# Positions of four tiles loaded into the residual buffer and added by VectorE, segment rows of full height

## The diff under test

The positions of tiles 0 to 3 are loaded straight into `h_all`, two tiles at a time, the second load behind the first, which is waited for; the query and key weights are asked for after that wait. TensorE places only the segment rows of these two pairs; the identity matmul of positions is gone for them and stays for tiles 4 to 7. VectorE adds the segment sum from PSUM to the positions (word `e`, new) and then, in a second instruction, the token rows. The one-hot matrix, its transpose and the block-diagonal segment rows have 128 rows where they had 12, the rest zeros, with one more memset. ScalarE copies the second half of the transposed one-hot matrix (word `i`), which VectorE copied before. The written order of work is a new one all through; the words of PLAN are left out below. In START the two `d` ahead of the first `p` are gone and others stand after it, and `d` occurs once in PLAN where it occurred four times.

```diff
@@ -93,65 +93,65 @@
 START = """
-i d d p0 p1 K0 K1 T0 t0 t1 d P02 N0 T1 N1 t2 d A0 A1 B0 B1 t3 q0 A2 P22 q1 A3 B2 N2 N3 r0 q2 q3 r1 S02 n0 r2 B3 n1 v0
-u0 C0 z0 r3 u1 C1 v1 S22 w0 C2 D0 n2 z1 z2 w1 u2 C3 p2 T2 k0 n3 u3 D1 z3 v2 w2 v3 D2 E0 D3 p3 s
+i p0 e0 d T0 p1 d t0 d t1 K0 K1 e1 P02 A0 A1 N0 N1 B0 q0 T1 t2 q1 t3 B1 A2 A3 B2 P22 N2 q2 N3 r0 u0 r1 S02 v0 q3 B3 C0
+n0 n1 d r2 u1 C1 z0 v1 w0 C2 r3 S22 z1 n2 z2 n3 D0 w1 u2 k0 d p2 D1 u3 C3 T2 z3 D2 v2 D3
 """
 PLAN = """
...
 """
 TAIL = """
-Y0 G6 F7 Y2 G7 H6 H7 d d l2 d m62 Y4 I6 I7 y0 y2 d X20 X21 y4 X22 X23 b2 X24 X25 g2 x202 x222 d d d x242 Y6 y6
+G6 G7 H6 H7 d l2 m62 Y2 Y4 b1 d I6 I7 X20 X21 d y0 g2 y2 b2 x202 x222 y4 X22 X23 X24 d X25 d x242 Y6 y6 d
 """
 PE_JOBS = "ABCDEFGHIXYW"
@@ -283,14 +283,14 @@
         ident_b = sb("ident_b", [P, P], BF16)
         idx_in, idx = sb("idx_in", [P, 2, TB], I32), sb("idx", [P, TB], I32)
-        idx_f, hot = sb("idx_f", [P, 2, TB]), sb("hot", [P, TB, KINDS])
+        idx_f, hot = sb("idx_f", [P, 2, TB]), sb("hot", [P, 2, P])
         gelu_f = gelu_0[:].rearrange("p j n -> p (j n)")
         aa1_in, aa2_in = gelu_f[:, 0:C], gelu_f[:, C:C + HID]
         rows_f = gelu_1[:].rearrange("p j n -> p (j n)")
-        seg_rows = rows_f[0:TH * KINDS, 2 * P:2 * P + TH * C].rearrange("k (t c) -> k t c", c=C)
-        hotT = rows_f[0:TH * KINDS, 0:2 * P].rearrange("k (h p) -> k h p", p=P)
+        seg_rows = rows_f[:, 2 * P:2 * P + TH * C].rearrange("k (t c) -> k t c", c=C)
+        hotT = rows_f[:, 0:2 * P].rearrange("k (h p) -> k h p", p=P)
         tok_rows = o_nat
         ps_s = ctx.enter_context(nc.psum_tensor("ps_s", [P, GH, NQ], F32))
@@ -300,12 +300,12 @@
         idx_loaded, seg_loaded, rows_loaded = (sem(n) for n in ("idx_loaded", "seg_loaded", "rows_loaded"))
         wqk_loaded, wv_loaded, wp_loaded, scales_loaded, w1_loaded, w2_loaded = (
             sem(n) for n in ("wqk_loaded", "wv_loaded", "wp_loaded", "scales_loaded", "w1_loaded", "w2_loaded"))
-        pos_loaded = [sem(f"pos_loaded{i}") for i in range(2)]
+        pos_loaded = [sem(f"pos_loaded{i}") for i in range(3)]
         tok_gathered = [sem(f"tok_gathered{t}") for t in range(TB)]
-        hot_ready, hot_mm, hot_copied, seg_mm, cen_mm = (
-            sem(n) for n in ("hot_ready", "hot_mm", "hot_copied", "seg_mm", "cen_mm"))
-        placed_mm, late_mm, late_embedded, rows_cleared = (
-            sem(n) for n in ("placed_mm", "late_mm", "late_embedded", "rows_cleared"))
+        hot_ready, hot_mm, hot_copied, late_hot_copied, cen_mm = (
+            sem(n) for n in ("hot_ready", "hot_mm", "hot_copied", "late_hot_copied", "cen_mm"))
+        placed_mm, placed, late_mm, late_embedded, rows_cleared = (
+            sem(n) for n in ("placed_mm", "placed", "late_mm", "late_embedded", "rows_cleared"))
         warm_ready, pool_step, dve_step, ident_ready = (
             sem(n) for n in ("warm_ready", "pool_step", "dve_step", "ident_ready"))
         idx_ready, ones_written, centred, embedded, measured, late_measured = (
@@ -361,7 +361,7 @@
             return (ps_j[:, 2] if k else ps_o[:])[0:KC, 0:2 * C]
         def hot_psum(half):
-            return ps_j[0:TH * KINDS, half, 0:P]
+            return ps_j[:, half, 0:P]
         def pair_psum(i):
             return (ps_s[:, 0], ps_s[:, 2], ps_o[:], ps_o[:])[i][:, 0:2 * C]
@@ -405,11 +405,14 @@
             pos_v = pos.rearrange("(p j) c -> p j c", j=TB)
             out_v = out.rearrange("b (p j) c -> p (b j) c", j=TB)
             sp.dma_start(idx_in[:, 0], x_tok.rearrange("b (p j) -> p (b j)", j=TB)).then_inc(idx_loaded, 16)
-            sp.dma_start(pos_sb[:, 0:TH], pos_v[:, 0:TH]).then_inc(pos_loaded[0], 16)
+            sp.dma_start(h_all[:, 0:2], pos_v[:, 0:2]).then_inc(pos_loaded[0], 16)
+
+            sp.wait_ge(pos_loaded[0], 16)
+            sp.dma_start(h_all[:, 2:TH], pos_v[:, 2:TH]).then_inc(pos_loaded[1], 16)
             sp.dma_start(wqk_nat[:], wqkv[0:2 * C].rearrange("(r p) c -> p r c", p=KC)).then_inc(wqk_loaded, 16)
             sp.wait_ge(wqk_loaded, 16)
-            sp.dma_start(pos_sb[:, TH:TB], pos_v[:, TH:TB]).then_inc(pos_loaded[1], 16)
+            sp.dma_start(pos_sb[:, TH:TB], pos_v[:, TH:TB]).then_inc(pos_loaded[2], 16)
             sp.wait_ge(tok_gathered[1], 16)
             sp.dma_start(wv[:], wv_t.rearrange("(k p) o -> p k o", p=KC)).then_inc(wv_loaded, 16)
@@ -543,6 +546,11 @@
             nc.scalar.activation(warm_sb[:], warm_sb[:], ACT.Exp)
+            def late_kinds():
+
+                act.wait_ge(hot_mm, 2)
+                nc.scalar.activation(hotT[:, 1], hot_psum(1), ACT.Copy).then_inc(late_hot_copied, 1)
+
             def centred_weights(k):
                 act.wait_ge(cen_mm, k + 1)
@@ -594,6 +602,8 @@
             for kind, at in ALL_WORK:
                 if kind == "s":
                     exps(at)
+                elif kind == "i":
+                    late_kinds()
                 elif kind == "K":
                     centred_weights(at[0])
                 elif kind == "T" and at[0] >= TH // 2:
@@ -653,6 +663,7 @@
             def start():
                 nc.vector.memset(seg_rows, 0.0).then_inc(rows_cleared, 1)
+                link(nc.vector.memset(hot[:], 0.0))
                 nc.vector.memset(v_sb[:, :, 0:H * VE].rearrange("p n (h e) -> p n h e", e=VE)[:, :, :, D], 1.0)
                 nc.vector.memset(v_sb[:, :, H * VE:VW], 1.0).then_inc(ones_written, 1)
@@ -662,11 +673,11 @@
                 link(ts(idx_f[:, 1], *wrapped(1, KINDS)))
                 for k in range(KINDS):
-                    last = ts(hot[:, :, k], idx_f[:, 1], float(k), None, ALU.is_equal)
+                    last = ts(hot[:, :, 0:TH * KINDS].rearrange("p h (t k) -> p h t k", k=KINDS)[:, :, :, k],
+                              idx_f[:, 1].rearrange("p (h t) -> p h t", h=2), float(k), None, ALU.is_equal)
                 last.then_inc(hot_ready, 1)
-                for half in range(2):
-                    dve.wait_ge(hot_mm, half + 1)
-                    nc.vector.tensor_copy(hotT[:, half], hot_psum(half)).then_inc(hot_copied, 1)
+                dve.wait_ge(hot_mm, 1)
+                nc.vector.tensor_copy(hotT[:, 0], hot_psum(0)).then_inc(hot_copied, 1)
             def constants():
@@ -685,14 +696,20 @@
                 link(nc.vector.reciprocal(iaw1[:], aw1_sb[:]))
                 nc.vector.reciprocal(iaw2[:], aw2_sb[:]).then_inc(scales_ready, 1)
+            def add_segments(i):
+
+                dve.wait_ge(placed_mm, i + 1)
+                dve.wait_ge(pos_loaded[i], 16)
+                pair = h_all[:, 2 * i:2 * i + 2]
+                tt(pair, pair_psum(i).rearrange("p (t c) -> p t c", t=2), pair, ALU.add).then_inc(placed, 1)
+
             def add_tokens(i):
-                dve.wait_ge(placed_mm, i + 1)
+                dve.wait_ge(placed, i + 1)
                 for t in (2 * i, 2 * i + 1):
                     dve.wait_ge(tok_gathered[t], 16)
-                pair = slice(2 * i, 2 * i + 2)
-                tt(h_all[:, pair], pair_psum(i).rearrange("p (t c) -> p t c", t=2), tok_rows[:, pair], ALU.add
-                   ).then_inc(embedded, 1)
+                pair = h_all[:, 2 * i:2 * i + 2]
+                tt(pair, tok_rows[:, 2 * i:2 * i + 2], pair, ALU.add).then_inc(embedded, 1)
             def first_stats(t):
@@ -899,7 +916,7 @@
                 else:
                     if kind == "T" and at[0] >= TH // 2:
                         continue
-                    does = {"T": add_tokens, "t": first_stats, "N": first_norm, "r": squares_sum,
+                    does = {"e": add_segments, "T": add_tokens, "t": first_stats, "N": first_norm, "r": squares_sum,
                             "W": weights_out, "F": divide_heads, "H": add_attention, "l": second_roots,
                             "Y": scale_result, "y": add_result}
                     if kind in does:
@@ -914,8 +931,7 @@
                 pe.wait_ge(hot_ready, 1)
                 for half in range(2):
-                    turn(hot_psum(half), hot[:, half * TH:(half + 1) * TH].rearrange("p t k -> p (t k)"), ident[:]
-                         ).then_inc(hot_mm, 1)
+                    turn(hot_psum(half), hot[:, half], ident[:]).then_inc(hot_mm, 1)
             def positions_and_segments(i):
@@ -925,15 +941,17 @@
                     pe.wait_ge(centred, 1)
                 if i == 3:
                     pe.wait_ge(late_embedded, 1)
-                pe.wait_ge(hot_copied, 1 + i // 2)
+                pe.wait_ge(hot_copied if i < TH // 2 else late_hot_copied, 1)
                 for t in range(2):
-                    mm(pair_psum(i)[:, t * C:(t + 1) * C], hotT[:, i // 2], seg_rows[:, (2 * i + t) % TH],
-                       start=(t == 0), stop=False)
-                pe.wait_ge(pos_loaded[i // 2], 16)
-                last = mm(pair_psum(i), ident[:], pos_sb[:, 2 * i:2 * i + 2].rearrange("p t c -> p (t c)"),
-                          start=False, stop=i < TH // 2)
```

(65 more changed lines are left out.)

## The program it belongs to

```python
h = segm_table[segment_label] + pos[None] + token_table[input_tensor]   # 3 kinds of segment, 8000 tokens
n = layernorm(h)
q, k, v = heads(n @ qkv_weight.T)                 # 12 heads of 16
a = softmax(layernorm(q) * 16 ** -0.5 @ layernorm(k).T) @ v
h = h + a @ proj_weight.T
x = quantise(layernorm(h)) @ quantise(w1).T       # rounded, clipped to -8..7, then rescaled, + b1
h = h + quantise(clip(gelu(x))) @ quantise(w2).T * scales + b2
```

## Baseline

| what | value |
|---|---|
| measured time, median of 3 | 182.23 us (181.95 to 183.29) |
| the profiled execution's own time | 182.41 us |
| its span, slowest core (all cores) | 180.6 us (177.9 to 180.6) |
| TensorE matmuls, busy | 159.8 us (89%) |
| ScalarE busy | 123.5 us (68%) |
| VectorE busy | 104.4 us (58%) |
| chain that ended last, TensorE's share | 69% |
| chain, DMA's share | 3% |
| granted TensorE clock, mean by core | 0.977 to 0.995 |

### Its profile

One profiled execution on the slowest core, in us unless ns is written; L12 is line 12 of the kernel. 1 busy time (PEld: TensorE's weight loads), 2 busy tenths in 40 slices (PEclk: granted clock), 3 DMA queues, 4 the chain that ended last, 5 costly groups with the idle time before them and its releaser, 6 DMA issues.

```text
span 180.6 us, 3859 instructions; the slowest of 8 cores (177.9 to 180.6 us)
## 1 busy us (share of the span) xinstructions
PE 159.8 (89%) x1534; PEld 83.8 (46%) x1534; DVE 104.4 (58%) x336; ACT 123.5 (68%) x160; POOL 39.0 (22%) x59
## 2 busy tenths in 40 slices
PE   0599999868999999997999999999998997989492
PEld 0558666523434534342343556334543343368481
DVE  5138369771233598968141537830466597847882
ACT  2002258497588579958999866999798999950190
POOL 6781002107500000258990000040002000000200
PEclk9999999999999999999999999999999999999758
DMA  3999480000000000000000000000000000000031
GB/s 28 190 159 164 147 195 17 4 0 0 4 0 2 4 0 0 4 2 5 0 4 0 0 4 0 4 0 4 0 0 4 0 4 2 0 0 4 0 131 44
DMA packets 3481, 5.08 MB, mean 28 GB/s; under 512 B 1052, under 2 KB 2600, under 8 KB 3464
## 3 DMA queue, kind: packets, MB, share of 16 engines
q1 hardware_dynamic: 2912, 4.04, 8.4%
q0 software_dynamic: 384, 0.79, 4.0%
q10 hardware_dynamic: 168, 0.01, 0.1%
HBM read 4.05 MB, written 0.79 MB: 27 GB/s over the span
## 4 chain that ended last, share of the span: by engine, by line
PE 69%; ACT 12%; DVE 9%; DMA 3%; issue 3%; POOL 2%; ACTq 1%; DVEq 0%
PE ps_o L1012 21%; PE ps_s L983 12%; ACT probs L581 8%; PE ps_j L1058 5%; PE ps_s L1058 3%; DMA gelu<-in_L_tok_segm_table 3%; PE ps_j L1068 3%; PE ps_j L1084 3%; PE ps_s L957 2%; PE ps_j L1110 2%; ACT gelu L591 2%; PE ps_j L1073 2%; PE ps_s L930 2%; PE ps_s L933 2%; PE ps_j L957 1%
## 5 line engine op out<-in xcount | busy, mean ns | idle before, releaser
L581 ACT ACTIVATE probs<-ps_s 128x1024 f32<-128x1024 f32 x96 | 92.0, 1026 | 16.6 <-PE ps_s L983 15.8
L1012 PE MATMUL ps_o<-probs,v_sb 128*32 128x256 f32 x768 | 55.3, 387 | 0.9 <-DVE o_sb L794 0.5
L983 PE MATMUL ps_s<-qT,kT 64*128 64x256 f16 (+1 forms) x288 | 35.3, 311 | 3.6 <-ACT probs L581 3.4
L1012 PEld LDWEIGHTS ps_o<-probs,v_sb 128*32 128x32 f32 x768 | 18.1, 108 | 22.6 <-issue 11.5
L983 PEld LDWEIGHTS ps_s<-qT,kT 64*128 64x128 f16 x288 | 9.7, 94 | 31.3 <-ACT probs L581 14.3
L518 POOL TENSOR_TENSOR h_all<-h_all,b_row 128x384 f32<-128x384 f32 (+1 forms) x3 | 3.8, 1270 | 71.4 <-DVE xq L830 71.4
L500 POOL TENSOR_TENSOR stack<-qk_n,stack 128x384 f16<-128x384 f32 x6 | 5.7, 958 | 44.0 <-DVE stack L757 28.1
L796 DVE COPY o_sb<-ps_o 128x256 f32<-128x256 f32 (+1 forms) x9 | 4.6, 512 | 9.4 <-PE ps_o L1012 9.4
L839 DVE TENSOR_SCALAR gelu<-gelu,ia,qlo 128x256 f32<-128x256 f32 (+1 forms) x18 | 7.6, 452 | 2.8 <-ACT gelu L591 2.7
L1068 PE MATMUL ps_j<-ident_h,stack 128*128 128x128 f16 x96 | 7.9, 220 | 1.4 <-DVE stack L763 0.8
L591 ACT ACTIVATE gelu<-ps_j,b_sb,s_sb 128x256 f32<-128x256 f32 (+1 forms) x15 | 8.4, 653 | 0.0
(11 more groups left out here) (169 smaller groups left out, 231.2 us busy)
## 6 DMA issues: line engine op xcount, KB each, us to landing
w_nat<-in_L_ffn_w SPq DMA_DIRECT2D x2, 576.0 KB, 10.0
hn<-in_positions SPq DMA_DIRECT2D x2, 384.0 KB
gelu<-in_L_ffn_alpha_a SPq DMA_DIRECT2D x1, 384.0 KB, 5.5
out<-h_all SPq DMA_DIRECT2D x1, 384.0 KB, 2.5
out<-h_all SPq DMA_DIRECT2D x2, 192.0 KB, 2.2
wqk_nat<-in_L_attn_qkv_weight SPq DMA_DIRECT2D x1, 288.0 KB, 6.3
wv<-in_values_weight_t SPq DMA_DIRECT2D x1, 144.0 KB
wp<-in_proj_weight_t SPq DMA_DIRECT2D x1, 144.0 KB, 10.3
```

The lines of the kernel that those rows point to most:

```text
L581: nc.scalar.activation(probs[:, u % PROBS, 2 * pair:2 * pair + 2], ps_s[:, 2 * pair:2 * pair + 2], ACT.Exp, scale=SCORE_SCALE).then_inc(ex ...
L983: last = mm(to, kT[rows, head // 2, m * P:(m + 1) * P], qT[rows, head // 2, first:first + width], start=True, stop=True)
L1012: last = mm(ps_o[32 * j:32 * (j + 1), columns], v_sb[:, m, (GH * group + j) * VE:(GH * group + j) * VE + 2 * D], src, start=(n == 0 and ha ...
```

## On the chip

The edit saved 0.76% of the run time.

The changed kernel takes 181.09 us (median of 20 runs, 179.72 to 182.87) where the kernel before takes 182.28 us (20 runs): a ratio of 0.9924, 95% interval 0.9902 to 0.9945, or 1.2 us. The prediction was 179.6 us. In some executions the four cores of one die run longer, at a lower clock than the other four; the ratios leave these executions out and the medians keep them.

A forecast was written before the change was run, and what follows sets the result against it. The prediction took TensorE to bound the first 20 us and the full attention stream after it. It summed 2.4 + 0.6 - 0.4 = 2.6 us, and 182.2 - 2.6 gave 179.6 us, range 177.4 to 181.9.

The forecast's parts named there:

- TensorE sets the end of the start; less work there, 2.4 us net, comes straight off, and 0.6 us for the segment table: First 20 us: two position matmuls gone, 3.2 us, 0.8 us back for filler; segment table lands sooner, 0.6 us.
- VectorE's loss of room costs 0.4 us of waits: Start, normalised tiles: VectorE 1.1 us more loaded, about three microseconds of room nearly closes; 0.4 us lost to waits.
- The segment table no longer competes with the weights: Start, loads: table competes with half the positions, not yet weights; lands up to 2 us sooner, counted as 0.6 us.
- The 2.6 us reach the end, as nothing pays them back: From start to kernel end: the 2.6 us saved reach the first exponential and then the end.
- The work of the attention stream is as it was: Attention, 80 to 145 us: TensorE's full stream keeps its work unchanged, so no gain or loss is counted there.
- The way it could end slower: Stream and start: VectorE's work placed worse, slow early matmuls longer; 183.7 us. Chance of over 1% slower 0.09.

## Looking back

### Why the time fell by less than forecast, and which steps were wrong

The main cause of the measured 1.2 us is a loss that took back most of a gain. The change shortened the attention stream by up to 3.7 us and brought the first transposes of normalised tiles forward by 2.5 us on the median core. But it left TensorE waiting for 1.9 to 3.2 us in the start, on five cores for the first normalised tiles and on three for the query and key weights. Its granted clock fell from 1.00 (2.4 GHz) to 0.50 (1.2 GHz) on all eight cores, and near 140 us on six of them again. With filler matmuls in these waits, and two half units of attention moved into the stretch near 140 us, the changed kernel took 177.36 us and not 181.09 us: 3.7 us, three times what the change won. The half units alone gave 1.2 us of this (179.90 us); the rest, some 2.5 us, goes with the filler in the start.

Step by step:

- *TensorE sets the end of the start; less work there, 2.4 us net, comes straight off, and 0.6 us for the segment table.* This step failed. Two matmuls of positions at 1.58 us each did go, and the segment table landed sooner: the first segment matmul started at 5.5 to 5.9 us and not at 7.6 to 8.5 us. TensorE also reached its full pace at 8.3 to 11.3 us and not at 15.5 to 19.0 us. So on the five cores that did not wait long for the weights its work ahead of the transposes ended at 12.3 to 13.0 us and not at 17.0 to 19.1 us, some 5.5 us sooner where 3.0 us were forecast. The first transposes moved only from 18.1 us to 15.5 us on the median core. That is about the 2.6 us that the prediction summed up, but for another reason, and so by luck: TensorE was no longer the limit. The limit became the gather of token rows (5.89 us from issue to landing, at 11.45 us on core 6) and then 4.0 us of additions, statistics and roots on VectorE, which ended no sooner than before: VectorE began to write the first normalised tile at 14.0 to 15.0 us before and at 14.3 to 15.2 us after. In the kernel before, that tile had lain ready for 2.3 to 3.7 us before TensorE turned it; the change used up all of this room. A chain that is cut passes the lead to the next one, and the engine that had led now waits.
- *VectorE's loss of room costs 0.4 us of waits.* The wait was seen and mis-sized, and its price was taken for its length. It came out at 2.0 to 3.2 us on five cores, and its price came behind it: eight projection passes took 5.46 us where the clock was low all through and 2.82 us where it was not. The median core started its first exponential only 0.6 us sooner (34.8 against 35.5 us). Cores that were low for 3.4 us started at 32.5 and 33.6 us, the one that was low for 17.1 us at 38.3 us. With the waits filled by matmuls that nobody reads, the transposes came no sooner on the slowest core (15.85 us), and yet the first exponential started at 31.1 to 32.7 us on every core. That rules out that VectorE alone set the start.
- *The segment table no longer competes with the weights.* So the later request of the query and key weights was counted as a gain only. This failed on three cores. The weights were asked for 3.6 to 3.9 us later and landed at 10.3 to 12.9 us and not at 7.0 to 8.8 us. On three cores TensorE waited 1.9 to 2.4 us for them, and there the clock fell first, at 12.6 to 13.2 us.
- *The 2.6 us reach the end, as nothing pays them back.* This failed for the metric. The median core did end 2.8 us sooner, 177.0 and not 179.8 us, which looks like the forecast and doesn't come about in its way. The slowest core ended 1.0 us sooner, since the falls differ in length from core to core and the cores came to lie 4.7 us apart.
- *The work of the attention stream is as it was.* This step failed too, in the other direction. The new order alone, on the old embedding, took 180.04 us, 2.3 us under the kernel before, and shortened the distance from first to last exponential from 121.4 to 117.8 us on all cores. Of these 3.7 us, 1.9 us are filler matmuls: sixteen passes in that stretch were cut to four. The diff said so plainly, `d` once in PLAN where it stood four times, and TensorE was busy for 62.67 of 65 us there, so their price could have been read: one filler word took 0.6 us of TensorE's time.
- *The way it could end slower.* The prediction named a slower early pace of TensorE as the danger, with its first two filler words gone. The place was right and the cause was not: TensorE had left its slow pace by 8.3 to 11.3 us on all eight cores, some 8 us sooner than before, and lost it again behind the waits. The full height of the one-hot matrix and the segment rows did that: with 12 rows again in the changed kernel, three cores left the slow pace at 12.6 to 13.7 us and five at 21.1 to 22.1 us. The time was the same, 180.75 us: five cores then ran the first projection at the slow pace and one after a fall.

The two halves of the change were worth 1.7 us (embedding alone, 180.59 us) and 2.3 us (order alone, 180.04 us), 4.0 us if they added up. Together they gave 1.2 us. (The intervals of the two halves touch or overlap that of the whole, so that each alone beats the whole is not shown; that the whole is less than the sum is what the falls explain.) With the embedding alone the clock fell for at most 6.8 us in the start and not later; with the order alone it did not fall before 160 us at all, as TensorE left its slow early pace only at 16.4 to 19.7 us and had no long wait behind that. Together it fell for up to 17.1 us and a second time. With filler and half units in place the whole gain was 5.2 us against a kernel before of 182.59 us in the same runs.

The Trainium skill, "TensorE: Matmul & The Clock Gate", Part 1, section "What's actually happening", has it that "the default state is throttled, and activity releases the throttle", and that the monitor does not start anew with the kernel. The traces agree with both: the first matmuls ran at half pace until 8.3 to 11.3 us, the clock read 0.50 behind a stretch in which TensorE was busy for 1.05 of 4 us, it held at 1.00 when that stretch was filled to 2.72 us, and the falls of one execution began anywhere from 12.6 to 16.7 us and differed in length.

What stays open is the fall near 140 us. With two half units of attention back in that stretch the time went from 0.9924 to 0.9854 of the kernel before, so something was lost there. But the order alone, with the same stretch, showed no fall there on any core, and with the half units back two or three of eight cores still fell a few microseconds later. Nor was the wait for the weights filled without the wait for the tiles, so how the 2.5 us of the start divide between the two is not known. One profile of each kernel can't tell how often that fall comes.

### What to carry to other kernels

When work is taken off an engine that leads the start, find what will lead next and how long the first engine will then stand still; on TensorE such a wait can cost more behind it than its own length, and filler in it costs nothing while nobody waits for TensorE. Ask the same of every load that a change puts off. Filler in a stretch where TensorE is full is plain cost, and should be counted like any other matmul. With several cores read the spread as well as the median: a gain that each core gets by luck of the clock is paid out at the rate of the unluckiest.

### What the runs showed of the hardware that was not expected

- In the start of the changed kernel a fall of the granted clock went with a wait of 1.9 to 3.2 us between busy stretches, and began anywhere from 1.9 us after the start of the wait to 1.3 us behind its end. The length of one wait did not decide it: with 12 rows, one core fell at 16.0 us with waits of 0.7 and 1.3 us, and with filler and half units in place one core held 1.00 through a wait of 2.1 us. Near 140 us the clock fell on core 0 although TensorE was busy for 7.61 of the 9 us before 141 us. On core 2 it held with 7.71 of 9 us.
- The early slow pace is not in the record of the granted clock, which has no entry there, and the views print 1.00. The first entry stands where the pace doubles: with 12 rows, core 0 has it at 12.6 us, and its centring passes take 0.16 us up to 12.6 us and 0.09 us from there. A mean clock by core leaves this stretch out.
- The height of the operands mattered to when that pace ended. With 12 rows filled it ended at 12.6 to 22.1 us, with 128 rows, of which 116 are zeros, at 8.3 to 11.3 us, although the segment matmuls are the same in number and width. Whether the segment matmuls did it or the transposes of the one-hot matrix, which grew too, was not taken apart.
- A fall of 6.8 us near 140 us cost 2.4 us of the stream (120.2 against 117.8 us), one of 3.4 us about 1 us.
